# The last layer's MLP products in float32r with split operands, and its norms on ScalarE

**Trace summary.** The page is one execution under the profiler, slowest core; times in us unless marked ns, Lnnn a source line. Parts: engine busy times, 40 slices in busy tenths (PEclk is TensorE's granted clock), DMA queues, the critical chain, the costliest instruction groups (busy, mean ns, idle before and its releaser), DMA issues.

```text
span 1951.6 us, 25700 instructions
## 1 busy us (share of the span) xinstructions
PE 1715.5 (88%) x8463; PEld 1015.6 (52%) x8463; DVE 1312.7 (67%) x2873; ACT 1112.6 (57%) x2118; POOL 611.0 (31%) x880
## 2 busy tenths in 40 slices
PE   2365576999989999988999999999999998999998
PEld 1144344667557657552445454544445444676766
DVE  5756877887876665577868686767686734656550
ACT  6644667878768763344675757565757564222221
POOL 0145655856645633610101010100001002334332
PEclk9755788989999999998999999999999999999999
DMA  9450000000000002303120303030303005000000
GB/s 375 123 167 1 24 6 20 20 1 20 15 1 14 20 4 67 66 18 68 26 47 11 61 2 71 2 68 5 68 5 68 5 3 152 3 11 22 12 22 22
DMA packets 94422, 83.57 MB, mean 43 GB/s; under 512 B 9881, under 2 KB 87842, under 8 KB 94034
## 3 DMA queue, kind: packets, MB, share of 16 engines
q1 hardware_dynamic: 94192, 81.91, 15.3%
q10 hardware_dynamic: 98, 0.03, 0.0%
HBM read 51.26 MB, written 5.09 MB: 29 GB/s over the span
## 4 chain that ended last, share of the span: by engine, by line
PE 41%; DVE 8%; ACT 6%; issue 1%; POOL 1%; POOLq 0%; DVEq 0%; ACTq 0%
PE k_psum L91 13%; PE k_psum L2536 6%; PE k_psum L2062 5%; PE k_psum L2123 5%; PE k_psum L2176 5%; PE k_psum L2053 4%; PE k_psum L97 3%; DVE l_small L2212 2%; ACT l_prob L2001 2%; ACT L2001 1%; ACT L2017 1%; ACT l_gu L2017 1%; DVE l_xn L2285 1%; DVE l_small L2199 1%; DVE l_xn L2287 1%
## 5 line engine op out<-in xcount | busy, mean ns | idle before, releaser
L2212 DVE TENSOR_REDUCE l_small<-k_psum 128x1 f32<-128x512 f32 x512 | 328.8, 684 | 124.6 <-PE k_psum L2176 121.7
L2001 ACT ACTIVATE l_prob<-k_psum 128x512 f32<-128x512 f32 x512 | 286.4, 596 | 196.6 <-PE k_psum L2053 193.4
L1985 POOL TENSOR_TENSOR k_x_res<-k_x_res,k_arena_a 128x256 f32<-128x256 f32 x32 | 23.3, 727 | 418.8 <-DVE k_arena_a L2256 418.8
L2062 PE MATMUL k_psum<-l_prob,l_v 128*32 128x512 f32 x1024 | 138.1, 612 | 0.2
L2123 PE MATMUL k_psum<-k_arena_a,l_gu 128*128 128x256 f32 x512 | 135.5, 393 | 0.7 <-ACT l_gu L2017 0.7
L91 PE MATMUL k_psum<-l_turned_over,k_arena_a 128*128 128x512 f32 x256 | 120.8, 596 | 4.2 <-ACT l_gu L2017 4.2
L91 PE MATMUL k_psum<-k_arena_b,l_w_f 128*128 128x512 f32 x256 | 123.9, 612 | 0.0
L1468 PE MATMUL k_psum<-l_w_f,k_arena_b 128*128 128x256 f32 x512 | 122.7, 386 | 0.2 <-ACT k_arena_b L1282 0.2
L91 PE MATMUL k_psum<-l_hT,k_arena_b 128*128 128x512 f32 x256 | 114.3, 592 | 0.0
L2536 PE MATMUL k_psum<-k_arena_b,l_gu 128*128 128x256 f32 x512 | 113.0, 379 | 0.0
L2123 PEld LDWEIGHTS k_psum<-k_arena_a,l_gu 128*128 128x128 f32 x512 | 97.9, 197 | 19.8 <-issue 2.2
(11 more groups left out here) (390 smaller groups left out, 3786.6 us busy)
## 6 DMA issues: line engine op xcount, KB each, us to landing
su_raw<-in_L_cond_wa SPq DMA_DIRECT2D x6, 1536.0 KB, 22.4
k_arena_b<-k_arena_c SPq DMA_DIRECT2D x32, 192.0 KB, 3.5
k_x_res<-in_x SPq DMA_DIRECT2D x1, 4096.0 KB, 19.7
k_arena_b<-k_arena_c SPq DMA_DIRECT2D x32, 128.0 KB, 3.2
out<-k_x_res SPq DMA_DIRECT2D x8, 512.0 KB, 2.9
l_mod_mlp<-mod SPq DMA_DIRECT2D x8, 384.0 KB, 3.6
l_qT<-k_arena_c SPq DMA_DIRECT2D x16, 192.0 KB, 3.7
l_kT<-k_arena_c SPq DMA_DIRECT2D x16, 192.0 KB, 3.2
```

Of the source, the lines that this page charges most:

```text
L2001: act.activation(prob[:, s % 2, j, :], psum[:, 2 + n % 2, :], ACT.Exp, scale=float(HD) ** -0.5).then_inc(exp_ready.sem, 1)
L2062: last = pe.matmul(psum[j * BLOCK:(j + 1) * BLOCK, 4, :], v[e % 2][:, kt, at:at + BLOCK], prob[:, n % 2, j, :], start=(kt == 0), stop=(kt ...
L2212: dve.tensor_reduce(mx[:, n % T, n // T:n // T + 1], psum[:, s_bank(e, n), :], AX.X, ALU.max).then_inc(max_ready.sem, 1)
```

**Timings so far.**

- time, median of 3 runs: 1958.85 us (1953.67 to 1962.32)
- span of the profiled execution: 1951.6 us
- PE busy: 1715.5 us (88%), 8463 instructions
- PEld busy: 1015.6 us (52%)
- DVE busy: 1312.7 us (67%)
- ACT busy: 1112.6 us (57%)
- POOL busy: 611.0 us (31%)
- mean granted TensorE clock: 0.939 of full speed
- f1 of the last layer (in L91): 256 records, 114.3 us
- f2 of the last layer (L2536): 512 records, 113.0 us

**Task.**

```python
def _L3_cond_ref(y, t, Wm, bm, Lam_re, Lam_im, B_re, B_im, C_re, C_im, D_diag, log_step, Wc, bc, W1, b1, W2, b2):
    ...
    y_mod = _ln(y) * (1 + scale_a[:, None]) + shift_a[:, None]
    a_y = _s5(y_mod, Lam_re, Lam_im, B_re, B_im, C_re, C_im, D_diag, log_step)
    y = y + gate_a[:, None] * a_y
    ...
    y_norm = _ln(y) * (1 + scale_c[:, None]) + shift_c[:, None]
    y_mod = y_norm * (1 + scale_ff[:, None]) + shift_ff[:, None]
    h = jax.nn.gelu(y_mod @ W1 + b1)        # (512 x 256) @ (256 x 1024) for each of 8 batches
    ff_y = h @ W2 + b2                      # (512 x 1024) @ (1024 x 256)
    return y + gate_ff[:, None] * ff_y
```

**Change tried.** Both MLP products take float32r operands. Each operand a is held as high (a copy of a written as float32r) and low (a minus high, written as float32r), and each product is high·high + high·low + low·high, added up in the same PSUM bank. So f1 has six matmuls of 512 columns for an output tile, and f2 has 24 of 256 columns. ScalarE writes the high parts: of the weights once, of hT by a second activation from PSUM, of the gelu by a copy from SBUF. VectorE subtracts for the low parts. The layer norms (xn, hn) go from VectorE to ScalarE as one activation each with a scale and a bias, for which GpSimd multiplies the mean by minus the root. Tiles move in SBUF, the gates are loaded after the weights, and turn2 comes after the second tile of f2 in place of the third.

```diff
-    ("f1", 7, 0), ("f2", 0, 0), ("f2", 1, 0), ("f2", 2, 0), ("turn2", 0, 1), ("f2", 3, 0))
+    ("f1", 7, 0), ("f2", 0, 0), ("f2", 1, 0), ("turn2", 0, 1), ("f2", 2, 0), ("f2", 3, 0))
 DVE_TURN3 = (
-    ("stats", 0, 2), ("xn", 0, 2), ("add", 0, 1), ("add", 1, 1), ("skip", 0, 2), ("stats2", 0, 1), ("hn", 0, 1),
-    ("scan", 0, 2), ("skip", 1, 2), ("f2", 0, 0), ("f2", 1, 0), ("f2", 2, 0), ("f2", 3, 0))
+    ("stats", 0, 2), ("add", 0, 1), ("add", 1, 1), ("low", 0, 0), ("skip", 0, 2), ("low", 1, 0), ("low", 2, 0), ("stats2", 0, 1), ("low", 3, 0),
+    ("low", 4, 0), ("low", 5, 0), ("skip", 1, 2), ("low", 6, 0), ("low", 7, 0), ("f2", 0, 0), ("scan", 0, 2), ("f2", 1, 0), ("lowT", 0, 1),
+    ("scan", 1, 2), ("f2", 2, 0), ("f2", 3, 0))
 ACT_TURN3 = (
-    ("f1", 0, 0), ("f1", 1, 0), ("f1", 2, 0), ("f1", 3, 0), ("turn", 0, 2), ("f1", 4, 0), ("f1", 5, 0), ("f1", 6, 0), ("f1", 7, 0), ("turn2", 0, 1))
+    ("f1", 0, 0), ("f1", 1, 0), ("high", 0, 0), ("xn", 0, 2), ("f1", 2, 0), ("high", 1, 0), ("f1", 3, 0), ("high", 2, 0), ("turn", 0, 2),
+    ("f1", 4, 0), ("high", 3, 0), ("f1", 5, 0), ("high", 4, 0), ("hn", 0, 1), ("f1", 6, 0), ("high", 5, 0), ("f1", 7, 0), ("high", 6, 0),
+    ("high", 7, 0), ("turn2", 0, 1))
...
 def act(act, items):
+            elif stage in ("xn", "hn"):
...
+                for t in range(T):
+                    act.activation(dst[:, t, :], x_tile(e, t), ACT.Identity, scale=root[:, t:t + 1], bias=mean_away[:, t:t + 1]).then_inc(done.sem, 1)
             elif stage == "turn2":
...
-                    act.activation(hT[:, k, :], psum[:, turn2_bank(e, k), :], ACT.Identity, scale=scale2[:, k, e:e + 1], bias=shift2[:, k, e:e + 1]
+                    act.activation(hT_whole[:, k, :], psum[:, turn2_bank(e, k), :], ACT.Identity, scale=scale2[:, k, e:e + 1], bias=shift2[:, k, e:e + 1]
                                    ).then_inc(hT_ready.sem, 1)
+                    act.activation(hT[:, k, :], psum[:, turn2_bank(e, k), :], ACT.Identity, scale=scale2[:, k, e:e + 1],
+                                   bias=shift2[:, k, e:e + 1]).then_inc(hT_high.sem, 1)
+            elif stage == "weights":
+
+                act.wait_ge(mlp_loaded, 16 * 2)
+                for k in range(KD):
+                    act.activation(w_1_high[:, k, :], w_1_whole[:, k, :], ACT.Copy).then_inc(w_high, 1)
+                for half_f in (slice(0, KF // 2), slice(KF // 2, KF)):
+                    act.activation(w_2[:, 1, half_f, :], w_2_whole[:, half_f, :], ACT.Copy).then_inc(w_high, 1)
+            elif stage == "high":
+
+                act.wait_ge(gu_ready.sem, gu_ready.at(e, n + 1))
+                act.activation(gu[:, n, :], gu_whole[:, n, :], ACT.Copy).then_inc(gu_high.sem, 1)
...
 def pe(pe, items):
             elif stage == "f1":
                 if n == 0:
-                    pe.wait_ge(hT_ready.sem, hT_ready.at(e, KD))
+                    pe.wait_ge(hT_split.sem, hT_split.at(e, KD))
                     if e == 0:
-                        pe.wait_ge(mlp_loaded, 16 * 2)
+                        pe.wait_ge(w_split, 4)
...
-                mm(nc, psum[:, n % 2, :], [(w_1[:, k, tok(n)], hT[:, k, :]) for k in range(KD)]).then_inc(f1_ready.sem, 1)
+                mm(nc, psum[:, n % 2, :], [(w[:, k, tok(n)], h[:, k, :]) for k in range(KD)
+                                           for w, h in ((w_1_high, hT), (w_1_high, hT_low), (w_1, hT))]).then_inc(f1_ready.sem, 1)
             elif stage == "f2":
...
                     if n == 0:
-                        pe.wait_ge(gu_ready.sem, gu_ready.at(e, f + 1))
-                    last = pe.matmul(psum[:, 2 + n % 2, 0:D], gu[:, f, tok(n)], w_2[:, f, :], start=(f == 0), stop=(f == KF - 1))
+                        pe.wait_ge(gu_split.sem, gu_split.at(e, f + 1))
+                    for i, (rows, high) in enumerate(((gu, 0), (gu_low, 1), (gu, 1))):
+                        last = pe.matmul(psum[:, 2 + n % 2, 0:D], rows[:, f, tok(n)], w_2[:, high, f, :],
+                                         start=(f == 0 and i == 0), stop=(f == KF - 1 and i == 2))
...
 def dve(dve, items):
-            elif stage in ("xn", "hn"):
...
+            elif stage == "low":
+
+                dve.wait_ge(gu_high.sem, gu_high.at(e, n + 1))
+                dve.tensor_tensor(gu_low[:, n, :], gu_whole[:, n, :], gu[:, n, :], ALU.subtract).then_inc(gu_split.sem, 1)
+            elif stage == "lowT":
+                for k in range(KD):
+                    dve.wait_ge(hT_high.sem, hT_high.at(e, k + 1))
+                    dve.tensor_tensor(hT_low[:, k, :], hT_whole[:, k, :], hT[:, k, :], ALU.subtract).then_inc(hT_split.sem, 1)
...
 ACT_LAST = {
+    ("st", 35, B - 1): (("xn", 0, 0),),
     ("st", 39, B - 1): (("turn", 0, 0),),
+    ("onturn", 1, B - 1): (("weights", 0, 0),),
+    ("turn2", 1, B - 1): (("xn", 0, 1),),
     ("f1", 3, B - 1): (("turn", 0, 1),),
-    ("f1", 7, B - 1): (("turn2", 0, 0),)}
+    ("f1", 7, B - 1): (("hn", 0, 0), ("turn2", 0, 0))}
...
 DVE_LAST = {
-    ("nkeep", 3, B - 1): (("stats", 0, 0), ("xn", 0, 0)),
+    ("nkeep", 3, B - 1): (("stats", 0, 0),),
     ("end", 0, B - 2): (("skip", 0, 0),),
-    ("divide", 1, B - 1): (("scan", 0, 0), ("skip", 1, 0)),
-    ("hn", 0, B - 1): (("stats", 0, 1), ("xn", 0, 1)),
-    ("end", 3, B - 2): (("add", 0, 0), ("add", 1, 0), ("skip", 0, 1), ("stats2", 0, 0), ("hn", 0, 0), ("scan", 0, 1), ("skip", 1, 1))}
+    ("divide", 1, B - 1): (("scan", 0, 0), ("scan", 1, 0), ("skip", 1, 0)),
+    ("hn", 0, B - 1): (("stats", 0, 1), ("weights", 0, 0)),
+    ("end", 3, B - 2): (("add", 0, 0), ("add", 1, 0), ("skip", 0, 1), ("stats2", 0, 0), ("scan", 0, 1), ("scan", 1, 1), ("skip", 1, 1)),
+    ("end", 3, B - 1): (("lowT", 0, 0),)}
```

More of the change, by code:

```diff
@@ L17 @@
 BF16 = mybir.dt.bfloat16
+F32R = mybir.dt.float32r
 U16 = mybir.dt.uint16
@@ L702 @@
 B2_AT, B1_AT = DECAY_AT + 2, DECAY_AT + 2 + D
-GATE_AT = KD * FF + KF * D
+W1_AT, W2_AT = 0, KD * FF
+GU_LOW_AT = KD * 4 * D
 def view(arena, at, *shape):
@@ L1817, with __init__ @@
 class Programs:
-    def __init__(self, sync, pool, act, pe, dve, rest=None, front_free=None, odd_free=None, banks_free=None, x_done=None, loads1=None, loads2=None):
+    def __init__(self, sync, pool, act, pe, dve, rest=None, front_free=None, odd_free=None, prob_free=None, banks_free=None, x_done=None, loads1=None, loads2=None):
         self.sync, self.pool, self.act, self.pe, self.dve = sync, pool, act, pe, dve
-        self.rest, self.front_free, self.odd_free, self.banks_free, self.x_done = rest, front_free, odd_free, banks_free, x_done
+        self.rest, self.front_free, self.odd_free, self.prob_free = rest, front_free, odd_free, prob_free
+        self.banks_free, self.x_done = banks_free, x_done
         self.loads1, self.loads2 = loads1, loads2
@@ L2300, in odd_free, with prob_free @@
         eng.wait_ge(st_ready.sem, st_ready.at(B - 1, UNITS))
+    def prob_free(eng):
+        eng.wait_ge(pv_ready.sem, pv_ready.at(B - 1, NG * T))
     def banks_free(pe, which):
@@ L2310, in x_done @@
         dve.wait_ge(x_ready.sem, x_ready.at(e, T))
-    return Programs(sync, pool, act, pe, dve, rest=rest, front_free=front_free, odd_free=odd_free, banks_free=banks_free, x_done=x_done)
+    return Programs(sync, pool, act, pe, dve, rest=rest, front_free=front_free, odd_free=odd_free, prob_free=prob_free, banks_free=banks_free, x_done=x_done)
 PE_TURN3 = (
     ("f1", 0, 0), ("f1", 1, 0), ("s5", 0, 1), ("f1", 2, 0), ("f1", 3, 0), ("turn", 0, 2), ("f1", 4, 0), ("f1", 5, 0), ("bu", 0, 2), ("f1", 6, 0),
-    ("f1", 7, 0), ("f2", 0, 0), ("f2", 1, 0), ("f2", 2, 0), ("turn2", 0, 1), ("f2", 3, 0))
+    ("f1", 7, 0), ("f2", 0, 0), ("f2", 1, 0), ("turn2", 0, 1), ("f2", 2, 0), ("f2", 3, 0))
 DVE_TURN3 = (
-    ("stats", 0, 2), ("xn", 0, 2), ("add", 0, 1), ("add", 1, 1), ("skip", 0, 2), ("stats2", 0, 1), ("hn", 0, 1),
-    ("scan", 0, 2), ("skip", 1, 2), ("f2", 0, 0), ("f2", 1, 0), ("f2", 2, 0), ("f2", 3, 0))
+    ("stats", 0, 2), ("add", 0, 1), ("add", 1, 1), ("low", 0, 0), ("skip", 0, 2), ("low", 1, 0), ("low", 2, 0), ("stats2", 0, 1), ("low", 3, 0),
+    ("low", 4, 0), ("low", 5, 0), ("skip", 1, 2), ("low", 6, 0), ("low", 7, 0), ("f2", 0, 0), ("scan", 0, 2), ("f2", 1, 0), ("lowT", 0, 1),
+    ("scan", 1, 2), ("f2", 2, 0), ("f2", 3, 0))
 ACT_TURN3 = (
-    ("f1", 0, 0), ("f1", 1, 0), ("f1", 2, 0), ("f1", 3, 0), ("turn", 0, 2), ("f1", 4, 0), ("f1", 5, 0), ("f1", 6, 0), ("f1", 7, 0), ("turn2", 0, 1))
+    ("f1", 0, 0), ("f1", 1, 0), ("high", 0, 0), ("xn", 0, 2), ("f1", 2, 0), ("high", 1, 0), ("f1", 3, 0), ("high", 2, 0), ("turn", 0, 2),
+    ("f1", 4, 0), ("high", 3, 0), ("f1", 5, 0), ("high", 4, 0), ("hn", 0, 1), ("f1", 6, 0), ("high", 5, 0), ("f1", 7, 0), ("high", 6, 0),
+    ("high", 7, 0), ("turn2", 0, 1))
 POOL_TURN3 = (
@@ L2330, with split_tiles, tile @@
     ("wc", (P, L)), ("ws", (P, L)), ("v", (P, L)), ("xs", (P, L)), ("small", (P, 128)))
+def split_tiles(nc, tiles):
+    with ExitStack() as ctx:
```

(85 more changed lines are left out.)

**Effect.** The edit hardly moved the run time (-0.2%).

The changed kernel takes 1949.44 us (median of 20 runs, 1948.01 to 1956.93) against 1954.17 us of the kernel before (20 runs). The ratio is 0.998, with a 95% interval of 0.9971 to 0.999: 0.2% faster. The profiled execution has a span of 1946.6 us, 5.0 us less than before.

A forecast was written before the change was run, and what follows sets the result against it. The prediction took TensorE to set the pace in the last layer, with turns of 32.74 us. Eight turns each gaining 6.8 us less 2 us of waiting, minus 4 us once, gave 34 us less: 1924 us, range 1899 to 1950.

The forecast's parts named there:

- The step on waiting: Last layer, per turn: ScalarE 18 us and VectorE about 24 us stay under TensorE's new turn; 2 us of new waiting.
- The step on the pass: Both MLP products: a float32r record takes half a float32 record's time, 0.215 and 0.108 us; 6.8 us less per turn.
- The weight loads: TensorE's 128-column float32 weight loads, from transposes at 109 ns each: such loads should just hide behind 256 columns.
- The once-only cost: Last layer: 4 us once for splitting the weights and the first hT.
- The sum: Whole kernel: 8 x (6.8 - 2) - 4 = 34 us less.
- The norms on ScalarE: Last layer, per turn: eight norms on ScalarE, estimated at 0.4 us each, 3.2 us in all.

**Why the prediction was wrong.**

The prediction was 1924 us (1899 to 1950), 34 us less than before; the kernel came out 5 us less, 0.2% faster, an outcome (within 0.5%) that was given a chance of 0.07. That 1949.44 us lies inside the range, at its very end, is luck: the forecast was taken from a median of 3 runs, 1958.85 us, and the 20 runs of the kernel before have 1954.17 us. It read the kernel before rightly: in a turn of 32.74 us TensorE was busy throughout. It also saw that part of the gain goes into waiting between ScalarE and the second product; it sized both the gain and the waiting wrongly.

**The main cause.** TensorE's two products got 5.03 us shorter per batch, 40 us in all, but the last layer's time fell by only 254.30 - 246.06 = 8.2 us: 32 us went into time that did not exist before. Most of it comes from the order of the steps. The norms stand in ScalarE's list ahead of the gelus of the third and the seventh tile; they wait for GpSimd's root (2.1 and 1.3 us in one turn), and behind them stand the gelus and the new copies, and behind those, on VectorE, the new subtractions, without which the second product's first tile can't end. With the same work in another order (hn behind the last copy; xn, its transposes and product, and the two skip steps later) the layer's 246.06 us became 223.80 us, 22.3 us less, and the kernel took 1929.19 us (the kernel before took 1957.4 us in the same set of runs). With hn alone moved it took 1935.39 us. As an estimate, about 6 of the 22.3 us are no waits but a lower clock behind waits: in three turns 30 passes of the second product took 5.59, 5.61 and 5.58 us where those of the other turns took 4.11 us, and the layer's first 12 passes took 4.58 us, where they took 3.06 us in the reordered kernel behind the same wait of 2.2 us.

The Trainium skill, on the page "TensorE: Matmul & The Clock Gate", section "Architectural detail: the array is 16× 32×32, not 1× 128×128", calls the queues of ScalarE and VectorE strict FIFO, while TensorE's can pull weight loads ahead. The traces agree: the gelu of the seventh tile starts at 1775.58 us, as hn ends, and with hn moved behind the copies it waited for TensorE's matmuls alone.

**The step on waiting.** The prediction added up the busy time of ScalarE and VectorE (18 and 24 us of a turn) and found both under TensorE's. That was close: 17.3 and 22.4 us were measured. From ScalarE's load during the first product (15.7 us against TensorE's 14.6) and the last tile's copy and subtraction it took 2 us of waiting per turn, 16 us in all. What failed is this size: it counted work, and not what each list stands still for. With 22.53 us for the products and the 5.19 us of TensorE's other work in a turn (1.73 + 1.72 + 0.87 + 0.87 us), TensorE needs 27.7 us; batches 0 to 5 took 192.2 us, (192.2 - 6 x 27.7) / 6 = 4.3 us more each. Batch 6, whose turn has no xn and needs 25.1 us, took 30.8. In all some 32 us were lost against the 16 forecast. In the better order some 10 us of them were left (223.80 us against TensorE's own 6 x 27.7 + 25.1 + 22.5 = 213.8), less than the 16; the 22 us that the order cost, lower clock included, were not in the sum. The last tile's copy and subtraction by themselves, in the last batch, cost 0.4 us.

**The step on the pass.** It assumed a float32r pass at half a float32 record's time, 0.215 us for 512 columns and 0.108 us for 256, and so 6.8 us less per turn. At clock 1.00, the 2.4 GHz level, the passes took 0.232 and 0.118 us, 5.03 us less. Eight turns lack 8 x 1.8 = 14 us of the forecast gain. The mechanism held, as a float32r pass is much shorter than a float32 record; its size was off.

The same page, section "Back-to-back issue gap", gives N / 2.4 + 2.5 ns between single matmuls of N columns at the full clock, an estimate of 216 and 109 ns here, the size that was assumed; the measured 232 and 118 ns lie above it, and the measurement decides. What holds a pass there was not isolated. The weight loads, which were expected to just hide behind 256 columns, are busy for 5.50 of 5.50 us in such a stretch of the second product (1881.9 to 1887.4 us), and for 8.40 of 10.40 us in one of the first (1919 to 1929.4 us).

**The once-only cost.** 4 us were set aside at the start of the layer; it starts 3.1 us later in the two profiles, and 2.2 us of that are TensorE's wait for the subtraction of the first hT.

**The sum.** 34 us, less 14 for the pass, less 16 for the additional waits and the clock after them, plus 1 for the start: 5 us, as the two spans show (1951.6 and 1946.6 us).

**The norms on ScalarE** were taken as 0.4 us each; they take 0.59 us. That they stand on ScalarE is not what was wrong: with them on VectorE and all else kept, VectorE waits for the roots instead, TensorE waits 19.4 us in all against 18.8 us, and the kernel took 1955.36 us. Its turn of 34.2 us is longer mainly by the clock, 0.90 over one turn. Nor does the splitting in itself take most of the gain: with the gelu's copies and subtractions left out of batches 1 to 7 the layer took 223.80 us, as with all of them in the better order.

**What to carry to other kernels.**

When a change makes the engine that sets the pace faster, add up not only how busy the others are but, for each list of steps, which step waits for what, and what stands behind it: here engines that were busy 55% and 71% of a turn held the one that was to be faster. A new link between a result and its use (a copy, a subtraction) turns every wait ahead of it in an engine's list into a wait of the consumer; put steps that wait for a long chain behind those that feed the pacing engine. Take the rate of an operation that no row shows as a range, not as the round half of its neighbour.

**What the runs showed of the hardware.**

A float32r pass shows as one record, where a float32 matmul shows as two. At clock 1.00 it took 0.232 us for 512 and 0.118 us for 256 columns, against two times 0.429 and two times 0.216 us in float32; three passes cost 81% and 82% of one float32 product.

The clock added to the loss in some turns of the changed kernel. Windows of 2 us (us; busy and instructions of PE, PEld, DVE, ACT, POOL; clock, DMA, GB/s), after TensorE had waited for the last subtractions up to 1779.28 us:

```profile
1779.00:1781.00 2.00, 1.72 (x10) 1.53 (x11) 1.28 (x4) 0.00 (x0) 0.00 (x0) 0.86 0.02 4
1781.00:1783.00 2.00, 2.00 (x11) 2.00 (x11) 1.94 (x3) 0.00 (x0) 1.47 (x2) 0.50 0.03 8
1783.00:1785.00 2.00, 2.00 (x16) 2.00 (x15) 1.93 (x3) 0.00 (x0) 0.00 (x0) 0.79 0.00 0
1785.00:1787.00 2.00, 2.00 (x19) 2.00 (x18) 0.53 (x2) 1.59 (x3) 1.43 (x2) 1.00 0.00 0
```

The granted clock falls to 0.50, the 1.2 GHz level, while TensorE is already busy again, and is back at 1.00 by 1785 us. The 30 passes from 1779.28 us on took 5.59 us where those of the turn before took 4.11 us, and the two turns with both norms and such a fall (batches 2 and 5) took 33.1 us against 31.4 to 31.6 us of the others; batch 6 has one too (5.58 us). TensorE had waited 1.12 us just before; the same wait ahead of 1747.68 us in the turn before brought no fall, and what decides it was not isolated. With the norms back on VectorE TensorE waited 2.75 us at once in one turn, and the 2 us window that follows (1815 to 1817 us) is at 0.51; the 30 passes after the last wait took 5.38 to 5.46 us in each of five turns. With hn moved behind the copies no turn shows such a fall behind these waits.
